# Wide matmuls on a constant table ahead of six waits of TensorE

**Profiler page.** The page is one execution under the profiler, slowest core; times in us unless marked ns, Lnnn a source line. Parts: engine busy times, 40 slices in busy tenths (PEclk is TensorE's granted clock), DMA queues, the critical chain, the costliest instruction groups (busy, mean ns, idle before and its releaser), DMA issues.

```text
span 5826.3 us, 87438 instructions
## 1 busy us (share of the span) xinstructions
PE 5037.2 (86%) x34596; PEld 3442.3 (59%) x34596; DVE 2835.0 (49%) x8068; ACT 1577.6 (27%) x3393; POOL 753.9 (13%) x1764
## 2 busy tenths in 40 slices
PE   4798898889888989899889888998889888997477
PEld 3566566666666666566656665666666665665255
DVE  3445454554455554554454545544555545544443
ACT  2232223223322332223223322233223322231100
POOL 2201111111011111110111111110111111100000
PEclk8788888888998998898988888989899898988677
DMA  1000000000000000000000000000000000000000
GB/s 60 4 3 4 3 5 5 5 5 5 3 5 3 5 5 5 5 5 3 5 3 5 5 5 5 5 4 4 3 4 5 5 5 3 3 1 4 25 0 0
DMA packets 19210, 33.40 MB, mean 6 GB/s; under 512 B 3150, under 2 KB 12640, under 8 KB 18304
## 3 DMA queue, kind: packets, MB, share of 16 engines
q1 hardware_dynamic: 10368, 19.53, 1.1%
q10 hardware_dynamic: 8448, 8.42, 0.6%
HBM read 19.45 MB, written 8.50 MB: 5 GB/s over the span
## 4 chain that ended last, share of the span: by engine, by line
PE 70%; DVE 23%; ACT 3%; issue 3%; DMA 0%; SPq 0%; POOL 0%; DVEq 0%; POOLq 0%; ACTq 0%
PE PS L680 69%; DVE t_mtok L1605 4%; DVE t_qk L1491 2%; DVE t_qkb L1590 1%; ACT t_h L1187 1%; DVE t_y L1509 1%; DVE t_smalla L1424 1%; DVE t_rsum L1645 1%; DVE t_qr L1580 1%; DVE t_sq L1576 1%; DVE t_qr L1578 1%; ACT t_qkb L1213 1%; DVE t_smalla L1425 1%; DVE t_smalla L1426 1%; DVE t_y L1787 1%
## 5 line engine op out<-in xcount | busy, mean ns | idle before, releaser
L680 PE MATMUL PS<-t_qr,t_km 128*128 128x256 f32 x2048 | 629.2, 403 | 0.0
L1229 ACT ACTIVATE t_att<-PS 86x940 f32<-86x940 f32 x256 | 243.1, 950 | 602.1 <-PE PS L680 601.5
L1632 DVE TENSOR_SCALAR t_km<-t_qr,t_headmask 128x256 f32<-128x256 f32 x512 | 205.4, 429 | 411.7 <-PE PS L680 411.7
L680 PEld LDWEIGHTS PS<-t_qr,t_km 128*128 128x128 f32 x2048 | 344.3, 200 | 101.6 <-issue 21.7
L1499 DVE TENSOR_REDUCE t_mtok<-PS 86x2 f32<-86x172 f32 (+2 forms) x768 | 315.8, 469 | 164.6 <-PE PS L680 164.6
L1293 ACT ACTIVATE t_att<-PS 128x512 f32<-128x512 f32 x512 | 304.7, 595 | 273.9 <-PE PS L680 273.1
L612 POOL TENSOR_TENSOR t_sq<-t_sq 128x258 f32<-128x258 f32 x256 | 173.3, 677 | 1399.8 <-ACT t_sq L1200 1398.8
L1605 DVE TENSOR_REDUCE t_mtok<-PS 128x2 f32<-128x512 f32 x512 | 344.7, 684 | 19.4 <-PE PS L680 15.0
L680 PE MATMUL PS<-t_qkb 128*128 128x256 bf16 (+3 forms) x2560 | 304.4, 271 | 45.0 <-DVE t_mtok L1605 44.4
L680 PEld LDWEIGHTS PS<-t_qk 64*86 64x86 f32 x3072 | 256.0, 178 | 139.3 <-issue 117.8
L680 PE MATMUL PS<-t_qk 64*86 64x214 f32 (+2 forms) x3072 | 321.6, 351 | 0.0
(11 more groups left out here) (308 smaller groups left out, 9292.0 us busy)
## 6 DMA issues: line engine op xcount, KB each, us to landing
t_img<-in_x SPq DMA_DIRECT2D x32, 256.0 KB, 2.7
out_tokens<-t_osb ACTq DMA_DIRECT2D x32, 172.0 KB
out_tokens<-t_osb ACTq DMA_DIRECT2D x32, 85.0 KB
t_wq<-in_wq SPq DMA_DIRECT2D x1, 1024.0 KB
t_wo<-in_wo SPq DMA_DIRECT2D x1, 1024.0 KB
t_wq<-in_ew SPq DMA_DIRECT2D x1, 1024.0 KB, 5.0
t_wo<-in_ew SPq DMA_DIRECT2D x1, 1024.0 KB, 7.8
t_wdet<-in_wdet SPq DMA_DIRECT2D x1, 768.0 KB
```

The costliest lines, as they stand in the source:

```text
L680: return pe.matmul(o, l, r, start=start, stop=stop, skip_group_check=loose)
L1229: A(pr0[:, k:k + 2, :], PS[0:TT, 0:2, 0:W0], ACT.Exp).then_inc(probs0.sem, 1)
L1632: V.tensor_scalar(km[:, h % 4, :], qr[:, 2 + c, 0:256], headmask[:, c, h:h + 1], None, ALU.mult).then_inc(km_ready.sem, 1)
```

**Starting point.**

- median of 3 runs: 5824.22 us (5823.24 to 5833.56)
- profiled execution, its own time: 5828.11 us
- span of the profiled execution: 5826.3 us
- mean granted TensorE clock over the span: 0.873
- TensorE busy (matmuls): 5037.2 us, 86%
- VectorE busy: 2835.0 us, 49%
- ScalarE busy: 1577.6 us, 27%
- chain that ended last: TensorE 70%, VectorE 23%, ScalarE 3%, issue 3%

**Computes.**

```python
h = tok(x)                                  # Haar analysis, weighted bands, synthesis
h = concatenate([cls_tok, h])               # 257 tokens of 256
h = h + attn0(layernorm(h))                 # 16 heads of 64 on 4 KV heads, window 128, rmsnorm of q and k
h = h + ffn0(layernorm(h))                  # fp8 activations, 8-bit weights
h = h + attn1(layernorm(h))                 # 16 heads of 16, layer norm of q and k per head, rope, full softmax
h = h + ffn1(layernorm(h))                  # shared SwiGLU and 8 routed experts, top 2
```

**Change tried.** A helper `keep_busy(bank, n)` issues n matmuls that multiply 128 columns of `w8b` by all 512 columns of `w8b` (bf16) and write a PSUM bank whose content isn't needed any more at that place. Nothing reads the products, and no semaphore is raised. Per image it is called ahead of six waits: 3 matmuls before the root of layer norm 0, 2 of layer norm 1, 7 of layer norm 3, 2 before the head norm root of the first layer, 3 of the second, and 4 before the reciprocal of the second layer's sums: 21 in all. Layer norm 2 gets none. In `middle` the wait for vlast_ready moves ahead of the added matmuls, which write the bank that it guards. All other engines are unchanged.

```diff
--- before.py
+++ after.py
@@ -686,6 +686,12 @@
             n_rec = pe.alloc_register("n_rec")
             pe.reg_mov(n_rec, 1)
 
+            def keep_busy(bank, n):
+                for _ in range(n):
+                    mm(PS[:, bank, :], w8b[:, 0, 0:P], w8b[:, :, :].rearrange("p c n -> p (c n)"))
+
+            fill = {n0: 3, n1: 2, n2: 0, n3: 7}
+
             def layernorm(nm, i):
                 pe.wait_ge(nm.src_ready.sem, nm.src_ready.at(i, 1))
                 for c in range(C):
@@ -701,6 +707,7 @@
                 m.then_inc(roots_due.sem, 1)
                 yield
                 yield
+                keep_busy(nm.mean_bank, fill[nm])
                 pe.wait_ge(nm.root_done.sem, nm.root_done.at(i, 1))
                 for t, (t0, tn) in enumerate(TILES):
                     m = mm(PS[:, nm.mean_bank, t0:t0 + tn], nm.small[:, 0, t:t + 1].broadcast_to([TT, P]),
@@ -759,6 +766,7 @@
                 m.then_inc(roots_due.sem, 1)
                 yield
                 pe.wait_ge(v0_ready.sem, v0_ready.at(i, 3))
+                keep_busy(5, 2)
                 pe.wait_ge(qk0_root.sem, qk0_root.at(i, 1))
                 for b in range(2):
                     for t, (t0, tn) in enumerate(TILES):
@@ -914,8 +922,9 @@
                 m.then_inc(roots_due.sem, 1)
                 yield
                 yield
+                pe.wait_ge(vlast_ready.sem, vlast_ready.at(i, 1))
+                keep_busy(4, 3)
                 pe.wait_ge(qk1_root.sem, qk1_root.at(i, 1))
-                pe.wait_ge(vlast_ready.sem, vlast_ready.at(i, 1))
                 for t, (t0, tn) in enumerate(TILES):
                     m = mm(PS[0:32, 4, t0:t0 + tn], root1[:, 0, t, :], ident[0:TT, 0:tn])
                 m.then_inc(root1_turned.sem, 1)
@@ -1025,6 +1034,7 @@
                     m = mm(PS[0:H, 0, 0:T], collect[:, g, :], zz[:, g, :], g == 0, g == 3)
                 m.then_inc(sums1.sem, 1)
                 yield
+                keep_busy(1, 4)
                 pe.wait_ge(rz_ready.sem, rz_ready.at(i, 1))
                 for n in range(4):
                     if n >= 2:
```

**Outcome.** Run time went down by 5.4%.

The kernel after takes 5506.62 us (median of 4 runs, 5497.12 to 5525.53) against 5824.66 us for the kernel before: a ratio of 0.9455, interval 0.9428 to 0.9482, 318 us less. The profiled execution took 5503.75 us at a mean granted clock of 0.933, where the kernel before had 0.873.

The account below looks back on a forecast made before the run. TensorE, at its granted clock, was taken to set the image loop's pace. 60% of 446 us is 268 us, less 30 us of overruns about 235 us off 5826, so 5,590 us, range 5,450 to 5,770.

Parts of the forecast that it names:

- How much low time goes: Image loop: of 1,220 us at the low clock level, 60% was taken to go.
- What a low microsecond returns: Image loop: a microsecond of busy TensorE at the low level gives 0.43 us back, with TensorE busy for 85%.
- the 268 us forecast: Image loop: gain from 60% of the 446 us that all its low time would give, before overruns.
- the 85%: Image loop: share of the 1,220 us at the low level in which TensorE was taken to be busy.
- What the matmuls cost: At the waits: 21 matmuls an image, about 0.28 us each, nearly all hidden; overruns perhaps 1 us an image, 30 us.
- Short waits against the long one: TensorE's waits in the image loop: short ones almost wholly covered, the long one keeping nearly 2 us idle.
- Why the clock still falls at the long wait: Layer norm 3's root: seven matmuls take 2.0 of 3.83 us, nearly 2 us stay idle, clock still falls in many images.
- That the short waits must be covered: Reciprocal and head norm, 1.04 and 1.0 us each: clock falls follow the waits, so matmuls inside them keep it up.
- The way to the other side: Short waits: clock falls as before, matmuls overrun at the low level, 1 to 1.5 us an image, about 5,865 us; slower 0.09.

**Why the prediction was right, and where its reasons were not.**

It said 5,590 us with a range of 5,450 to 5,770; the kernel took 5506.62 us, 318 us less than before where 235 were forecast.

**The main cause is TensorE's clock.** At the lower of its two levels (1.2 instead of 2.4 GHz) stood 1480 us of the span before and 737 us after, by the mean granted clocks of 0.873 and 0.933. TensorE's old work took 375.5 us less busy time. The added matmuls brought this by being near the stretches where the clock fell: with the same 672 matmuls far from the waits, in a stretch of full clock, the kernel took 5997.5 us (clock 0.869); with them right behind the waits 5696.3 (0.926); ahead of the waits, as in the change, 5506.6 (0.933). So the account is: 173 us lost where they are far (an estimated 145 us for the matmuls at 0.216 us each, the rest with a lower clock), 301 us back for being near, and another 190 us back for being ahead of the waits.

**How much low time goes: right in sum.** The prediction took 60% of an estimated 1,220 us in the image loop, 732 us. The page's clock gives 1480 - 737 = 743 us. It did not go only where the prediction looked for it: the stretches round the long wait alone gave 191 us (358 before, 167 after, in the middle of the loop).

**What a low microsecond returns: the mis-sized term.** The prediction reckoned 0.85 x 0.43 = 0.37 us, the 0.43 from a pair of matmuls that took 0.56 us at one level and 0.99 us at the other. Measured: 375.5 / 743 = 0.51 us. That puts 107 us more on the credit side than the 268 us forecast. (Rows of old and added matmuls overlap by some 30 us in all; counted to the old work instead, it gives back 345 us, 0.46 for each low microsecond.) Part of the error is in how the pair was read. Its two rows start at 2535.69 and 2546.55 us of the kernel before and run on past the start of the next group:

```profile
2536.18 1.04 PE L680 MATMUL PS<-t_qk 64*86 64x214 f32 x12
...
2547.47 1.87 PE L680 MATMUL PS<-t_qk 64*86 64x214 f32 x12
```

From start to start the pair took 2536.18 - 2535.69 = 0.49 us ahead of the wait and 2547.47 - 2546.55 = 0.92 us behind it, so (0.92 - 0.49) / 0.92 = 0.47 of a low microsecond comes back. The larger part is in the 85%. As a reading of the kernel before it was right: TensorE is busy in 1288 of its 1475 us of low time, 87%. But the low time that went was not such a mixture. By the clock records and the instructions of the two traces the old work done at the lower level fell from 1288 to 526 us, by 762 us, which is 1.03 for each microsecond of low time gone; of the low time that is left, 105 us are spent on the added matmuls. The Trainium skill, TensorE: Matmul & The Clock Gate, section Terms, puts the penalty at the low time multiplied by the share of the clock that is withheld, a half at these levels; as an estimate from that page, 743 x 0.5 = 372 us, and the trace's 375.5 us agree with it.

**What the matmuls cost: nearly as small as forecast.** 30 us were allowed. 226.8 us of new busy time replaced 175.6 us of idle time, which leaves 51 us. The forecast had each matmul at 0.28 us; at the full level they start 0.216 us apart, the seven at the long wait, at the lower level, 0.42 us apart. The two size errors, 107 us more gain and 21 us more cost, make up the 86 us by which the span's fall of 324 us exceeds the forecast of 238 before rounding.

**Short waits against the long one: right.** The forecast put most of the gain on the short waits. With the matmuls at the short waits alone the kernel took 5615.5 us (205 less), with the seven at the long wait alone 5716.8 (104 less), together 318 less.

**Why the clock still falls at the long wait: wrong.** The prediction said the seven matmuls would take 2.0 of 3.83 us and leave nearly 2 us idle, and the clock would fall because of that. It falls in almost every image (26 low stretches after, 28 before), but not because of idle time that the seven leave: in 28 of 32 images it is already down when they begin, they take about 3.2 us and fill the wait to its end. What they change is the length: 167 us in 26 stretches, 6.4 us each, instead of 358 in 28, 12.8 us each. With fourteen the time went up by 50 us to 5557.1, the clock fell there as often (27 stretches), and the mean clock was the same within the scatter of the runs (0.932 to 0.938 against 0.930 to 0.936).

**That the short waits must be covered: not shown, and partly refuted.** The prediction's picture was that the clock falls because TensorE waits, and stays up when the wait is filled. With the matmuls behind their waits TensorE waits as long as before (161.2 us for the two layer norms, 40.8 for the second head norm), and most of the low time is gone all the same. At layer norm 0 no low stretch is left either way (19 before). The sums' reciprocal is the exception: 14 stretches before, 9 with the four matmuls behind the wait, 2 with them ahead of it. What covering does beside that is to make the matmuls nearly free: moving them from behind the waits to ahead of them gives 190 us. Nearly all of it is idle time, by this estimate: with the matmuls behind the waits TensorE is busy for 4849 us and idle for 851, and 161 of the added matmuls have no record, some 35 us at 0.216 us each. Put right by these, it is busy for 4884 us, as in the kernel after (4888), and idle for 816 us, 203 us more than there (613.5). Less the added matmuls (190 + 35 us), 4659 us of old work are left, 378 us less than before: with the waits uncovered the old work gained as much as in the whole change (375.5).

The way to the other side, that the clock falls as before and the matmuls overrun at the lower level, did not come about: the four at the reciprocal took 1.04 us in the median, at the full level in all 32 images. Of the groups only the seven ran at the lower level in nearly every image.

**What to carry to other kernels.**

Where an engine's row shows two durations for one instruction form, look at the granted clock in short windows before counting idle time: half of the low time in which the engine works is to be had, and here that was more than all the waits filled. In this kernel wide matmuls into a PSUM bank whose content isn't needed helped when they stood near the place where the clock fell, and were nearly free as long as a wait hid them; the same work in the one other place tried was pure cost (3%). Size them with the duration at the clock that they will meet: seven at the long wait fitted because they ran at half speed, and fourteen lost 50 us without a clearly higher clock. And compare the numbers of weight loads and matmuls on the page before reading an idle time: a matmul without a record looks like a wait.

**What was unexpected about the hardware.**

The clock fell in a stretch in which TensorE had no gap. In a later image of the kernel after, the timeline and the windows show TensorE busy throughout; the clock drops near 2532.5 us ((1 - 0.56) / 0.5 x 4 = 3.5 us of the second window are low), and the turn of layer norm 1 takes 1.50 us where it took 0.90 in another image:

```profile
2530.03 1.02 PE L680 MATMUL PS<-t_att,t_vx 86*64 86x214 f32 x12
2530.98 1.08 PE L680 MATMUL PS<-t_ones,t_csqa 128*86 128x1 f32 x12
2531.92 0.59 PE L680 MATMUL PS<-t_w8b 128*128 128x512 bf16 x2
2532.36 1.50 PE L680 MATMUL PS<-t_ident,t_smallb 86*128 86x86 f32 x6
```
```profile
2528.00:2532.00 4.00, 4.00 (x50) 3.62 (x50) 1.93 (x11) 2.22 (x4) 0.00 (x0) 1.00 0.00 0
2532.00:2536.00 4.00, 3.21 (x13) 1.83 (x12) 2.30 (x6) 0.00 (x0) 1.20 (x1) 0.56 0.00 0
```

(The window of 2532 to 2536 us holds the 0.79 us of idle time that come later, at 2534 us.) This image is no exception: of the 26 falls at the long wait in the kernel after, 19 come with no idle time over 0.3 us at a stretch in the 9 us ahead of them. Together with the run that had the same matmuls behind the waits and kept the clock up, this says that a fall can't be read from the idle column alone: a busy engine lost its clock, and one that had just sat idle for an estimated 0.99 us kept it. What separates the two cases was not tried. A new fall also appeared in the faster kernel, behind TensorE's wait for t_klast (the last token's keys of the second attention layer, written by VectorE), whose total grew from 27.7 to 45.0 us: 17 low stretches of 116 us, against one of 20 us in that place before.
